# Patch projection with uncentred weights in five pieces, its scaling, splitting and turning done beside it, and 14 tiles of the weighted sum on TensorE

**Profiler page.** One profiled execution on the slowest core, in us unless ns is written; L12 is line 12 of the kernel. 1 busy time (PEld: TensorE's weight loads), 2 busy tenths in 40 slices (PEclk: granted clock), 3 DMA queues, 4 the chain that ended last, 5 costly groups with the idle time before them and its releaser, 6 DMA issues. The chain is left out here.

```text
span 1366.4 us, 26258 instructions
## 1 busy us (share of the span) xinstructions
PE 911.5 (67%) x8607; PEld 652.9 (48%) x8608; DVE 834.9 (61%) x1398; ACT 557.6 (41%) x974; POOL 476.1 (35%) x385
## 2 busy tenths in 40 slices
PE   2693754726879999912678787887771205999990
PEld 2693332323545666612355554555561103777770
DVE  3685967576764444556278788888638841333335
ACT  0243110053543333315577677675303432444441
POOL 4203225933601222204465465554202382222220
PEclk9897556966999999965689899998795556999995
DMA  5250400022731222141300000000002262111114
GB/s 138 60 171 15 125 12 0 0 86 80 229 116 32 58 57 58 54 189 59 85 2 1 3 1 2 2 2 2 1 0 88 80 241 57 52 54 54 54 43 162
DMA packets 53513, 86.25 MB, mean 63 GB/s; under 512 B 19108, under 2 KB 44168, under 8 KB 50368
## 3 DMA queue, kind: packets, MB, share of 16 engines
q1 hardware_dynamic: 45305, 69.55, 16.7%
q0 software_dynamic: 7584, 15.62, 3.3%
q10 hardware_dynamic: 551, 0.06, 0.0%
HBM read 58.89 MB, written 25.92 MB: 62 GB/s over the span
## 5 line engine op out<-in xcount | busy, mean ns | idle before, releaser
L816 POOL DMA_INDIRECT sums<-f_ys,f_xb x86 | 82.5, 960 | 333.8 <-DVE f_ys L984 333.8
L974 DVE TENSOR_TENSOR f_gl<-f_pt,f_gh 128x512 f16<-128x512 f32 (+1 forms) x104 | 82.8, 796 | 118.5 <-ACT f_gh L866 118.4
L1034 PE MATMUL f_py<-f_w,f_gh 128*128 (+1 forms) x1004 | 118.5, 247 | 6.7 <-DVE h L979 4.7
L968 DVE SCALAR_TENSOR_TENSOR f_g<-f_ph,f_act 128x512 f32<-128x512 f32 x61 | 42.1, 689 | 96.8 <-ACT f_act L855 96.8
L810 POOL DMA_INDIRECT slots<-f_xr,f_pos x72 | 78.4, 1089 | 56.0 <-DVEq L946 34.7
L1034 PEld LDWEIGHTS f_py<-f_w,f_gh 128*128 128x128 f16 x1004 | 88.1, 98 | 9.9 <-DVE f_gl L974 4.9
L1405 POOL TENSOR_TENSOR at_qsl<-at_qs,at_qsh 128x864 f16<-128x864 f32 x32 | 58.4, 1825 | 93.7 <-ACT at_qsh L1294 84.9
L855 ACT ACTIVATE f_act<-f_ph 128x512 f32<-128x512 f32 x61 | 36.4, 597 | 121.4 <-PE f_ph L87 121.0
L1045 PE MATMUL f_pt<-ident,f_g 128*128 128x128 f32 x502 | 72.1, 273 | 12.2 <-DVE f_gl L974 12.2
L866 ACT ACTIVATE f_gh<-f_pt 128x512 f16<-128x512 f32 (+1 forms) x104 | 71.3, 685 | 14.4 <-PE f_pt L1045 14.3
L1045 PEld LDWEIGHTS f_pt<-ident,f_g 128*128 128x128 f32 x502 | 60.4, 141 | 30.0 <-DVE f_g L968 14.3
(11 more groups left out here) (356 smaller groups left out, 2942.0 us busy)
## 6 DMA issues: line engine op xcount, KB each, us to landing
f_wst<-in_f_w SPq DMA_DIRECT2D x9, 1408.0 KB, 6.5
f_wst<-in_f_w SPq DMA_DIRECT2D x8, 1344.0 KB, 7.4
pp_x<-in_x SPq DMA_DIRECT2D x18, 480.0 KB, 3.3
f_xb<-slots SPq DMA_DIRECT2D x86, 96.0 KB, 1.9
f_xr<-sums SPq DMA_DIRECT2D x6, 1152.0 KB, 7.7
slots<-fill SPq DMA_DIRECT2D x10, 679.0 KB, 10.3
pp_wl<-in_tok_w SPq DMA_DIRECT2D x5, 720.0 KB, 13.9
f_xb<-slots SPq DMA_DIRECT2D x86, 33.0 KB, 1.8
```

The lines of the kernel that those rows point to most:

```text
L816: nc.gpsimd.indirect_dma_start(out=sums, out_offset=bass.IndirectOffsetOnAxis(ap=xb[u][:, ROW + DB - 1:ROW + DB].bitcast(I32), axis=0), in ...
L974: TT(gl[:, u % 2], pt[:].rearrange("p (m q) -> p m q", m=nm), gh[:, u % 2], ALU.subtract).then_inc(gl_done, 1)
L1034: ins = nc.tensor.matmul(py[:, 0:D], a[:, v, k, :], w[:, e, o + k * D:o + (k + 1) * D], start=(j == 0 and k == 0), stop=(j == 2 and k == n ...
```

**Timings so far.**

| what | us |
|---|---|
| median of 3 runs (lowest, highest) | 1364.5 (1362.72, 1368.19) |
| profiled execution, own time | 1368.11 |
| profiled execution, span | 1366.4 |
| 0.00 to 22.63: loads alone, DMA share 0.77, 172 GB/s | 22.6 |
| 22.63 to 53.50: weights summed, column sums, centred, split | 30.9 |
| 53.50 to 107.7: 18 tiles; steady turns begin at 96.38, 99.23, 102.09 (a tile in 2.86), granted clock 1.00 | 54.2 |
| 107.7 to 133.1: roots, scaling of rows, splitting and turning of h | 25.4 |
| 133.1 to 220.5: dynamic convolution up to its weighted sum | 87.4 |
| 220.50 to 273.98: weighted sum, granted clock 0.91 | 53.5 |
| whole span: PE busy 911.5 (67%), DVE 834.9 (61%), ACT 557.6 (41%), POOL 476.1 (35%), mean granted clock 0.823 | |

**Computes.**

```python
def tok(x, ln_weight, ln_bias, proj_weight, proj_bias):
    xc = concatenate([x] + [shift2d(x, s) for s in shifts], axis=1)   # 5 shifted copies, 15 channels
    t = patches of 16 x 16 of xc, one row of 3840 values each
    mu, var = mean(t), mean((t - mu) ** 2)
    tn = (t - mu) * rsqrt(var + 1e-05) * ln_weight + ln_bias
    return einsum('bnk,dk->bnd', tn, proj_weight) + proj_bias

def attn(h):                          # dynamic convolution, 9 taps
    kern = softmax(grouped convolution of h, projected to 9 values a head)
    v = h @ pt_w.T + pt_b
    out = sum over the 9 taps of shifted v * kern
h = layernorm(h + attn(h))
```

**Change tried.** The two blocks ahead of the convolution (constants, projection) and the splitting block become one. The weight slices lie as five contiguous pieces, and the pixel tiles have six buffers for two. ScalarE scales the first slice, VectorE alone adds the other four with one fused step for each block. The weights stay uncentred: the mean of a row times the column sums is subtracted from each projected tile instead (fold). The statistics are closed in groups of three tiles; ScalarE scales, POOL adds the bias, ScalarE and POOL split, and TensorE turns the tiles of a group while later tiles are projected. The last group's bias and split are VectorE's. In the weighted sum TS goes from 12 to 14 tiles on TensorE.

```diff
-def patch_projection(nc, dr, h, ident):
+def patch_embedding(nc, dr, h, xx, idents, fill):
...
+        R, GT = 6, 3
+        NG = NT // GT
...
         @block.sync
         def _(sp):
+            sp.dma_start(lnw[:], dr["tok_lnw"]).then_inc(lnw_in, 16)
             for u in range(2):
                 sp.dma_start(x[u][:], dr["x"][u]).then_inc(x_in[u], 16)
+            for s in range(SHIFTS):
+                sp.dma_start(wl[:, s], dr["tok_w"][s]).then_inc(w_in[s], 16)
+            for t in range(2, NT):
+                if t >= R:
+                    sp.wait_ge(x_turned, t - R + 1)
+                    sp.wait_ge(x_counted, t - R + 1)
+                sp.dma_start(x[t % R][:], dr["x"][t]).then_inc(x_in[t % R], 16)
         @block.gpsimd
         def _(pool):
...
+            pool.wait_ge(rows_out, 2)
+            def add_bias(g):
+                pool.wait_ge(h_scaled, (g + 1) * GT)
+                nc.gpsimd.tensor_tensor(h[:, group(g), :], h[:, group(g), :], each(bias), ALU.add).then_inc(h_done, 1)
+            def split_lo(g):
+                pool.wait_ge(s_hi, g + 1)
+                a = group(g)
+                nc.gpsimd.tensor_tensor(sl[:, a, 0:D], h[:, a, :], sh[:, a, 0:D], ALU.subtract)
+                nc.gpsimd.tensor_tensor(sl[:, a, D:2 * P], h[:, a, P:D], sh[:, a, D:2 * P], ALU.subtract).then_inc(s_lo, 1)
+            for g in range(NG - 1):
+                add_bias(g)
+                if g:
+                    split_lo(g - 1)
+            split_lo(NG - 2)
...
         @block.scalar
         def _(act):
+            for dst, name in ((cw, rows(dr["tok_class"], P)), (lnb, dr["tok_lnb"]), (pbias, dr["tok_b"].rearrange("(a n) -> a n", a=1))):
+                act.dma_start(dst[:], name).then_inc(small_in, 16)
+            def split_x(t):
+                act.wait_ge(x_turned, t + 1)
+                if t >= 2:
+                    act.wait_ge(mm_done, t - 1)
+                nc.scalar.activation(xh[:, t % 2], xt[t % 2][:].rearrange("p (k q) -> p k q", k=NK), ACT.Copy).then_inc(x_hi, 1)
+            def scale(t):
+                act.wait_ge(rstd_done, t // GT + 1)
+                act.wait_ge(acc_out, t + 1)
+                nc.scalar.activation(h[:, t, :], h[:, t, :], ACT.Copy, scale=rstd[:, t:t + 1]).then_inc(h_scaled, 1)
+            def root(g):
+                act.wait_ge(var_done, g + 1)
+                nc.scalar.activation(rstd[:, group(g)], rstd[:, group(g)], ACT.Sqrt).then_inc(std_done, 1)
+            def split_hi(g):
+                act.wait_ge(h_done, g + 1)
+                a = group(g)
+                nc.scalar.activation(sh[:, a, 0:D], h[:, a, :], ACT.Copy)
+                nc.scalar.activation(sh[:, a, D:2 * P], h[:, a, P:D], ACT.Copy).then_inc(s_hi, 1)
+            def unload(t):
+                act.wait_ge(s_turned, t + 1)
+                nc.scalar.activation(xx[:, :, :, t, :].rearrange("p s c q -> p (s c) q"), tt[t % 2][:, 0], ACT.Copy).then_inc(s_out, 1)
+            act.wait_ge(lnw_in, 16)
+            act.wait_ge(w_in[0], 16)
+            for k in range(NK):
+                ins = nc.scalar.activation(wsum[:, k, :], wl[:, 0, k, :], ACT.Copy, scale=lnw[:, k:k + 1])
+            ins.then_inc(first_scaled, 1)
+            split_x(0)
+            split_x(1)
+            for b in range(2):
+                a = slice(b * HK, (b + 1) * HK)
+                act.wait_ge(wsum_part, b + 1)
+                nc.scalar.activation(wh[:, a], wsum[:, a], ACT.Copy, scale=WS).then_inc(w_hi, 1)
+            for i in range(NT + 9):
+                if 2 <= i < NT:
+                    split_x(i)
+                if i % GT == 0 and i // GT < NG:
+                    root(i // GT)
+                if 0 <= i - 2 < NT:
+                    scale(i - 2)
+                if 0 <= i - 9 and i < NT + 4:
+                    unload(i - 9)
+                if i % GT == 2 and 0 <= i // GT - 2 < NG - 1:
+                    split_hi(i // GT - 2)
+                if i == NT + 3:
+                    split_hi(NG - 1)
+                if i >= NT + 4:
+                    unload(i - 9)
         @block.vector
         def _(dve):
...
+            def count(t):
+                dve.wait_ge(x_in[t % R], 16 * (t // R + 1))
...
+            def variances(g):
+                a = group(g)
+                dve.wait_ge(x_counted, (g + 1) * GT)
+                stat_ch.link(nc.vector.tensor_tensor(st[:, a], st[:, a], cw[:].rearrange("p (a n) -> p a n", a=1).to_broadcast([P, GT, len(CLASSES) * 6]), ALU.mult))
+                for t in range(NT)[a]:
+                    ins = nc.vector.bn_aggr(mv[:, t, :], st[:, t, :])
+                stat_ch.link(ins)
+                nc.vector.tensor_scalar(rstd[:, a], mv[:, a, 1], EPS, None, ALU.add).then_inc(var_done, 1)
+            def inverses(g):
+                a = group(g)
+                dve.wait_ge(std_done, g + 1)
+                stat_ch.link(nc.vector.reciprocal(rstd[:, a], rstd[:, a]))
+                nc.vector.tensor_scalar(rstd[:, a], rstd[:, a], -1.0 / WS, None, ALU.mult).then_inc(rstd_done, 1)
+            def split_x(t):
+                dve.wait_ge(x_hi, t + 1)
+                if t >= 2:
+                    dve.wait_ge(mm_done, t - 1)
+                nc.vector.tensor_tensor(xl[:, t % 2], xt[t % 2][:].rearrange("p (k q) -> p k q", k=NK), xh[:, t % 2],
+                                        ALU.subtract).then_inc(x_lo, 1)
+            def fold(t):
                 dve.wait_ge(mm_done, t + 1)
+                nc.vector.scalar_tensor_tensor(h[:, t, :], colsum[:], mv[:, t, 0:1], acc[t % 2][:, 0:D], ALU.mult, ALU.subtract).then_inc(acc_out, 1)
+            count(0)
+            count(1)
+            dve.wait_ge(first_scaled, 1)
+            for s in range(1, SHIFTS):
+                dve.wait_ge(w_in[s], 16)
+                for k in range(NK):
+                    ins = nc.vector.scalar_tensor_tensor(wsum[:, k, :], wl[:, s, k, :], lnw[:, s * NK + k:s * NK + k + 1],
+                                                         wsum[:, k, :], ALU.mult, ALU.add)
+                    if s == SHIFTS - 1 and k % HK == HK - 1:
+                        ins.then_inc(wsum_part, 1)
+                if s < SHIFTS - 1:
+                    wsum_ch.link(ins)
+                if s == 1:
+                    split_x(0)
+                    split_x(1)
+            for b in range(2):
+                a = slice(b * HK, (b + 1) * HK)
+                dve.wait_ge(w_hi, b + 1)
+                nc.vector.scalar_tensor_tensor(wlo[:, a], wsum[:, a], WS, wh[:, a], ALU.mult, ALU.subtract).then_inc(w_ready, 1)
+            dve.wait_ge(small_in, 48)
+            count(2)
+            variances(0)
+            dve.wait_ge(sums_done, 1)
+            nc.vector.tensor_scalar(colsum[:], ps[:, 0:D], WS, None, ALU.mult).then_inc(rows_out, 1)
             dve.wait_ge(bias_done, 1)
+            nc.vector.tensor_copy(bias[:], ps2[:, 0:D]).then_inc(rows_out, 1)
+            dve.wait_ge(rows_out, 2)
+            for i in range(NT + 1):
+                if 2 <= i < NT:
+                    split_x(i)
+                if i:
+                    fold(i - 1)
+                if i + 3 < NT:
+                    count(i + 3)
+                if i % GT == 1:
+                    inverses(i // GT)
+                if i % GT == 2 and i // GT + 1 < NG:
+                    variances(i // GT + 1)
+            g = NG - 1
+            dve.wait_ge(h_scaled, NT)
+            nc.vector.tensor_tensor(h[:, group(g), :], h[:, group(g), :], each(bias), ALU.add).then_inc(h_done, 1)
+            dve.wait_ge(s_hi, NG)
+            nc.vector.tensor_tensor(sl[:, group(g), 0:D], h[:, group(g), :], sh[:, group(g), 0:D], ALU.subtract)
+            nc.vector.tensor_tensor(sl[:, group(g), D:2 * P], h[:, group(g), P:D], sh[:, group(g), D:2 * P], ALU.subtract).then_inc(s_lo_last, 1)
         @block.tensor
         def _(pe):
...
+            def project(t):
+                pe.wait_ge(x_lo, t + 1)
+                if t >= 2:
+                    pe.wait_ge(acc_out, t - 1)
...
+            def turn_s(t):
+                if t < NT - GT:
+                    pe.wait_ge(s_lo, t // GT + 1)
+                else:
+                    pe.wait_ge(s_lo_last, 1)
+                if t >= 2:
+                    pe.wait_ge(s_out, t - 1)
+                for i, s in enumerate((sh, sl)):
+                    for m in range(2):
+                        ins = nc.tensor.transpose(tt[t % 2][:, 0, 2 * i + m, :], s[:, t, m * P:(m + 1) * P], ident16[:])
+                ins.then_inc(s_turned, 1)
+            pe.wait_ge(ident_set, 2)
+            pe.wait_ge(ones_set, 1)
+            turn_x(0)
+            turn_x(1)
+            pe.wait_ge(small_in, 48)
+            for s in range(SHIFTS):
+                pe.wait_ge(w_in[s], 16)
+                for k in range(NK):
+                    j = s * NK + k
+                    nc.tensor.matmul(ps2[:, 0:D], lnb[:, j:j + 1].to_broadcast([KC, P]), wl[:, s, k, :], start=(j == 0), stop=False)
```

(142 more changed lines are left out.)

**Outcome.** The kernel now needs 2.6% less time.

| kernel | median us (lowest, highest) | ratio to the kernel before, 95% interval |
|---|---|---|
| before | 1363.61 (1362.33, 1368.19) | 1 |
| changed | 1328.27 (1326.45, 1331.87) | 0.9738, 0.9707 to 0.9769 |

What follows compares the result with a forecast made beforehand. The prediction took a serial chain on one core to bound the stretch up to the convolution. Starting the convolution 24 us earlier plus 5 us from the weighted sum gave 29 us saved: 1336 us, range 1322 to 1352.

Steps and rivals of the forecast that it cites:

- The start of the loop: Before the first projection: summed weights ready near 27 to 28 us, first projection at about 33 us instead of 57.0.
- strongest danger: Small loads land last again at 22 us, first projection held until 42, VectorE needs 5 us a tile: 1366 us.
- The loop: Eighteen projected tiles: VectorE needs some 3.7 us a tile, above TensorE's 2.86 plus 0.5 for turning; 67 us, to 100.
- The tail: After the loop: the last group's scale, bias, split and turns take about 8 us; convolution starts near 109.
- The weighted sum: Convolution's last step: with 4 tiles on POOL for 6, VectorE's wait falls from 2.5 to 1.7 us; 5 us saved.
- 24 forecast for the stage: Projection stage, up to the convolution's loads: the convolution starts near 109 us instead of 133.2, 24 us earlier.

**Why the prediction was right in its direction and 7 us short in its size.**

The forecast was 1336 us in 1322 to 1352; measured 1328.27.

**The main cause.** Of the 35.3 us saved, the projection stage accounts for 31.2 by the two traces. Its largest term is that the first product of the projection starts 25.7 us earlier, at 31.3 us in place of 57.1; the loop behind it is 8.4 us longer and the tail 13.9 shorter. The largest single part of the 25.7 is a wait: all summing of weights waited for five small loads of which it needed one. With that wait alone narrowed in the kernel before, the first product came 12.5 us earlier and the kernel took 1351.34 us against 1362.35. (2.2 of the 12.5 us are column sums that ran at the full granted clock, since TensorE no longer idled 9.77 us before them.) Centring is the next: put back into the changed kernel it delays the first product by 5.5 us and the convolution by 6.8, and the kernel took 1336.24 us, 8.0 more (timed in a later round, in which the kernel before took 1362.35 us and not 1363.61; this and the two like differences below are uncertain by some 6 us). The two effects were measured in different kernels, so adding them is an estimate. The 7.7 us that are left of the 25.7 belong to tiles turned ahead, fused summing, bias products that no longer wait and loads issued 3 us earlier; they were not separated. The earlier issue of the slices can't have given much: the first slice landed at 11.1 us, behind two pixel tiles, and with the narrowed wait in the kernel before it was already being scaled at 9.9.

**The start of the loop: right in mechanism.** The prediction put the end of the summed weights at 27 to 28 us and the first product at 33; they came at 28.6 and 31.3. It had named as its strongest danger that the small loads would land last again. They did not: TensorE's bias products, which wait for them, began at 11.18 with the first slice. In the kernel before the small loads, 0.06 MB, were issued by 6.5 us and the last landed at 22.6, while 4.7 MB of slices and pixels went through at 200 to 260 GB/s; the changed kernel issues three on ScalarE's queue from 0.8 to 2.2 us, ahead of the slices, with 281 packets on that queue for 551. The Trainium skill, "DMA: Bandwidth & Descriptors", section "Queues, rings and completion order", says that each DMA engine takes the queues in turn, a packet at a time. Small loads that share the engines with large ones and land late, as in the trace of before, are compatible with it; no run here changed the order alone.

**The loop: this step failed in size.** The prediction let VectorE alone set the pace, at 3.7 us a tile, and gave the loop 67 us. It took 59.0, 3.28 a tile. VectorE was busy for 53.1 us of it, 2.95 a tile. Of the 18 tiles' statistics between 15 and 16 and of 18 splits 16 fall into the loop, the rest is done before it, and the prediction multiplied the full sum by 18: this takes 6.0 us off the 67. The variances and inverses, put at 0.6 us a tile, came to 0.5, and a turning of h, put at 0.5 us of TensorE, to 0.22. That VectorE is a bound was right: with the statistics halved the loop fell to 55.3 us. But it is not alone, since TensorE's 18 tiles of 2.86 us and nine turnings give 53.5 us by themselves; the rest of the 59.0 is TensorE waiting, 4.4 us for VectorE's splits and 1.0 for GpSimd's. Where the turns were after the loop as well, the loop took 56.7 us with full statistics and 51.5 with half.

**The tail: too short by 3 us.** From the last product to the convolution's first load 8 to 9 us were forecast and 11.6 measured, against 25.5 before. Loop and tail together make 70.6 us, where 76 were forecast and 76.1 taken before. With all scaling, splits and turns put after the loop the two make 76.2 and the kernel takes 1337.59 us, 9.3 more: doing them beside the loop is worth 5.7 us at the start of the convolution. Without that the changed loop is 6.1 us longer than the one before and its tail 6.0 us shorter, as the tail runs in six overlapping groups.

**The weighted sum: right.** The forecast was a wait of 1.7 us in each period and 5 us in all; the wait is 1.70, the period 5.46 and the stretch 6.3 us shorter than before. With 12 tiles put back into the changed kernel the period is 6.27 again, the stretch 4.6 us longer and the kernel 7.5. The other 1.7 of the 6.3 us come from TensorE's last products of the stage, which ran at a granted clock of 0.53 for 3 us in the one trace of before. VectorE's product holds GpSimd's addition off: 768 columns took 1.81 us alone and 5.31 beside a product, 1152 took 2.62 and 6.12. The Trainium skill, "SBUF — State Buffer", section "Who interferes with whom", says that a VectorE instruction with two SBUF inputs and a GpSimd one that reads SBUF contend, and that the ports the two engines share are an exclusive lock; the 3.5 us added in both sizes agree with that.

Summed by the terms of the prediction: 24 forecast for the stage, 31.2 measured; 5 forecast for the weighted sum, 6.3 measured. Of the first difference the loop makes 8, the start 2, the tail takes back 3. In the medians 28.5 us of forecast (1364.5 to 1336) stand against 35.3.

**What to carry to other kernels.**

Give each consumer its own semaphore: a count that gathers all small loads makes the first computation wait for loads that it does not need: here it began 12.7 us later, and the kernel took 11.0 us more. When work is moved beside a loop, count for each engine what falls inside the loop and what is done before it; with two engines close to the bound, taking work from one pays only until the other is reached. Where additions on GpSimd and products on VectorE each read two inputs from on-chip memory, as here, add their times instead of taking the greater.

**What the runs showed of the hardware that was not expected.**

- GpSimd's additions beside VectorE's products were longer by the same 3.5 us with 768 and with 1152 columns, so the delay is one of waiting and does not grow with GpSimd's work.
- The last of 57 KB of small loads landed at 22.6 us beside 4.7 MB of large ones, about 16 us after its issue; the first of them, in the kernel with the narrowed wait, was there by 9.9 us.
- After TensorE had idled for 5.14 us eight fp16 products took 1.46 us at a granted clock of 0.50, where without that pause they took 0.82 at 1.00. After 9.77 us of idleness sixteen float32 products took 4.96 us, and 2.76 right behind other products.
